# One RWKV layer on eight cores: unstacked 32-row LoRA mixes, and elementwise work placed on ScalarE and POOL

## The edit

The mixes no longer use the stack: each is a plain float32 product over the 32 rows that belong to it, and the loads, roundings and residues (split_w, split_t) fall away, as do the zeros in the tanh tile, which is now written by one activation. The fifth slice of maa_w2 comes in with decay_w2. ScalarE takes the norms of tiles 2 and 3 (first norm) and 0 and 1 (second norm), the scaling of the blends of tiles 0 and 1, the scaling of the second half's LoRA input, and the addition of the offset for the second half's r and g mixes; POOL takes the additions and products that belong to these, and the differences of tiles 0, 2 and 3 (first) and 0 and 1 (second). The multiplication of a slot by k and its scans are two steps, and the DMA of a slot and that of the v rows too; in the list each new step stands where the old one held it.

```diff
-STACKED = (range(3, len(KINDS)), range(len(KINDS)))
-
-MIX_IN = {"mix_rg": ("fWk", range(3, len(KINDS))), "mix_wkv": ("fWv", range(3))}
 VECTOR_TURNS = (2, 3)
+MIX_BY_ACT = ((1, "r"), (1, "g"))
+NORM_BY_ACT = {1: (2, 3), 2: (0, 1)}
+SHIFT_BY_POOL = {1: (0, 2, 3), 2: (0, 1)}
+BLEND_BY_ACT = (0, 1)
+LOW_BY_ACT = (1,)
+READ_BY_DVE = ()
...
+        ("turn", 1, 1), ("shift", 1, 1), ("low_rank", 0), ("mix", 0, "w", 0), ("mix", 0, "v", 0), ("mix", 0, "v", 1),
+        ("mix", 0, "w", 1), ("stats", 1, 2), ("stats", 1, 3), ("mix", 0, "k", 0), ("norm", 1, 2), ("mix", 0, "k", 1),
+        ("project", 0, 0, "v"), ("project", 0, 1, "v"), ("mix", 0, "r", 0), ("decay", 0), ("mix", 0, "g", 0),
+        ("norm", 1, 3), ("mix", 0, "r", 1), ("turn", 1, 2), ("project", 0, 2, "v"), ("project", 0, 3, "v"),
+        ("project", 0, 0, "w"), ("mix", 0, "g", 1), ("project", 0, 0, "k"), ("fade", 0, 0), ("shift", 1, 2),
+        ("fetch", 0, 0, 0), ("kv", 0, 0, 0), ("slot", 0, 0, 0), ("fetch", 0, 0, 1), ("kv", 0, 0, 1),
+        ("slot", 0, 0, 1), ("rows", 0), ("project", 0, 0, "r"), ("project", 0, 1, "r"), ("diagonal", 0),
+        ("read", 0, 0, 0), ("read", 0, 0, 1), ("project", 0, 1, "w"), ("fetch", 0, 0, 2), ("kv", 0, 0, 2),
+        ("slot", 0, 0, 2), ("turn", 1, 3), ("fetch", 0, 0, 3), ("kv", 0, 0, 3), ("slot", 0, 0, 3), ("reduce", 0, 0),
...
+            def fetch(b, g, i):
...
+            def rows(s):
+
+                b, g = divmod(s, G)
+                sp.wait_ge(v_set, G * (b + 1))
+                wait(sp, dv_set, s - 1)
+                for q in range(Q):
+                    sp.dma_start(v_rows[32 * q:32 * q + 32, s % 2, :], v_all[b][g::G, q, :]).then_inc(v_rows_in[s % 2], 16)
 
...
-            def mix(b, kind, pair):
-                n = KINDS.index(kind)
-                if n in STACKED[b]:
-                    pe.wait_ge(w_low_set, split_order.index(n) + 1)
-                    pe.wait_ge(t_both_set, b + 1)
-                    lhs, rhs = mix_w[:, n, :], t_stack[:, n, :]
-                else:
-
-                    pe.wait_ge(small_in["lora2"], 16)
-                    pe.wait_ge(t_set, n + 1)
-                    lhs, rhs = small["lora2"][:, :], t_all[:, n, :]
-                dst = bank_of(d_banks, mul_set[kind], G * b + 2 * pair + 2)
+            def mix(b, kinds, pair):
+
+                pe.wait_ge(small_in["lora2"], 16)
+                pe.wait_ge(small_in["second"], 16)
+                pe.wait_ge(t_set, b + 1)
+                if "g" in kinds:
+                    pe.wait_ge(tg_set, QUARTERS * (b + 1))
+                into = [bank_of(d_banks, *mix_read(b, kind, pair)) for kind in kinds]
                 for e in range(2):
                     c = 2 * pair + e
-                    last = nc.tensor.matmul(dst[:, N * e:N * e + N], lhs[:, P * c:P * c + P], rhs,
-                                            start=True, stop=True)
-                last.then_inc(d_full, 1)
+                    for kind, dst in zip(kinds, into):
+                        n = KINDS.index(kind)
+                        rows = slice(LORA * n, LORA * n + LORA)
+                        lhs, rhs = (small["second"][tg], tanhs[tg, :]) if kind == "g" else (small["lora2"][rows], t_all[rows, :])
+                        last = nc.tensor.matmul(dst[:, N * e:N * e + N], lhs[:, P * c:P * c + P], rhs, start=True, stop=True)
+                        if e == 1:
+                            last.then_inc(d_full, 1)
 
...
-                    pe.wait_ge(xr_set, G * n + c + 1)
+                    pe.wait_ge(*blend_done("fmaa_r", n, c))
...
+            def shift_scaled(b):
+                if b not in LOW_BY_ACT:
+                    return
+                act.wait_ge(sx_set, TILES * (b + 1))
+                for c in range(G):
+                    nc.scalar.activation(xxx[:, c, :], sx[:, c, cols(b)], ACT.Copy, scale=vec("maa_x", c))\
+                        .then_inc(xmul_set, 1)
+
+            def mix(b, kinds, pair):
+                for kind in kinds:
+                    if (b, kind) not in MIX_BY_ACT:
+                        continue
+                    act.wait_ge(d_full, d_number["mix", b, kind, pair])
+                    wait(act, {"v": v_set, "k": k_full, "r": r_set, "g": gate_set}[kind], G * b)
+                    src = ps_d[(d_number["mix", b, kind, pair] - 1) % 2]
+                    for e in range(2):
+                        c = 2 * pair + e
+                        nc.scalar.activation(mixed[kind][:, c, :], src[:, N * e:N * e + N], ACT.Identity,
+                                             bias=vec(f"maa_{kind}", c)).then_inc(offset_set[kind], 1)
+
+            def norm(k, n):
+                if n not in NORM_BY_ACT[k]:
+                    return
+                act.wait_ge(ln_mean_rs[k], NORM_BY_ACT[k].index(n) + 1)
+                if n >= 2:
+                    act.wait_ge(ln_out[k], turned(k, n - 2))
+                    if k == 1:
+                        act.wait_ge(ln_out_v, len(VECTOR_TURNS) * TILES)
+                elif k == 2:
+                    act.wait_ge(ln_out[1], turned(1, ALL - 1))
+                nc.scalar.activation(xn[k][:, n % 2, :], x_all[:, n, :], ACT.Identity, bias=mean_rs[k][:, n:n + 1],
+                                     scale=rs[k][:, n:n + 1]).then_inc(ln_norm_a[k], 1)
+
+            def blend(name, n):
+                if n not in BLEND_BY_ACT:
+                    return
+                act.wait_ge(*shifted(n))
+                wait(act, rk_set, n - 1)
+                into = {"fmaa_r": xr2, "fmaa_k": xk2}[name]
+                for c in range(G):
+                    nc.scalar.activation(into[:, n % 2, c, :], sxc[:, n % 2, c, :], ACT.Copy, scale=vec(name, c))\
+                        .then_inc(part_set[name], 1)
+
             def low_rank(b):
                 for kind in KINDS:
                     wait(act, mul_set[kind], G * b)
                 src = job()
-                if b == 0:
-                    act.wait_ge(t_zeroed, 1)
-                for n in range(len(KINDS) - 1):
-                    at = slice(LORA * n, LORA * n + LORA)
-                    nc.scalar.activation(t_all[at, n, :], src[at, 0:N], ACT.Tanh).then_inc(t_set, 1)
+                nc.scalar.activation(t_all[:, :], src[:, 0:N], ACT.Tanh).then_inc(t_set, 1)
                 src = job()
                 for t in range(QUARTERS):
                     rows = slice(LORA * t, LORA * t + LORA)
                     nc.scalar.activation(tanhs[tg, quarter(t)], src[rows, 0:N // QUARTERS], ACT.Tanh).then_inc(tg_set, 1)
-
-            def split_w(at):
-
-                n, raw, load = raw_w[at]
-                act.wait_ge(mix_in[load], 16)
-                nc.scalar.activation(mix_w[:, n, :], raw, ACT.Copy).then_inc(w_high_set, 1)
-
-            def split_t(b):
-
-                for n in STACKED[b]:
-                    if n < len(KINDS) - 1:
-                        act.wait_ge(t_set, (len(KINDS) - 1) * b + n + 1)
-                    else:
-                        act.wait_ge(tg_set, QUARTERS * (b + 1))
-                    nc.scalar.activation(t_high[rows_of[n], n // 4, :], raw_t(n), ACT.Copy)\
-                        .then_inc(t_high_set, 1)
-                for at, n in enumerate(STACKED[b]):
-                    act.wait_ge(t_high_set, splits(b - 1) + at + 1)
-                    nc.scalar.activation(t_stack[0:LORA, n, :], t_high[rows_of[n], n // 4, :], ACT.Copy)\
-                        .then_inc(t_hi_set, 1)
-                act.wait_ge(t_hi_set, splits(b))
-                act.wait_ge(t_lo_set, splits(b))
-                kinds = slice(STACKED[b][0], len(KINDS))
-                nc.scalar.activation(t_stack[2 * LORA:, kinds, :], t_stack[0:2 * LORA, kinds, :], ACT.Copy)\
-                    .then_inc(t_both_set, 1)
 
...
             def norm(k, n):
+                if n in NORM_BY_ACT[k]:
+                    return
...
-                if k == 1 and n == 0:
+                if n in SHIFT_BY_POOL[k]:
...
             def low_rank(b):
+                if b in LOW_BY_ACT:
+                    return
...
-            def split_t(b):
-                for at, n in enumerate(STACKED[b]):
-                    dve.wait_ge(t_high_set, splits(b - 1) + at + 1)
-                    high = t_high[rows_of[n], n // 4, :].bitcast(F32)
-                    nc.vector.tensor_tensor(t_stack[LORA:2 * LORA, n, :], raw_t(n), high, ALU.subtract).then_inc(t_lo_set, 1)
-
-            def mix(b, kind, pair):
-
-                if kind == "w":
-                    wait(dve, td_set, TILES * b)
-                else:
-                    wait(dve, {"v": v_set, "k": k_full, "r": r_set, "g": gate_set}[kind], G * b)
-                src = job()
-                for e in range(2):
-                    c = 2 * pair + e
-                    nc.vector.scalar_tensor_tensor(mixed[kind][:, c, :], src[:, N * e:N * e + N], vec(f"maa_{kind}", c),
-                                                   sx[:, c, cols(b)], ALU.add, ALU.mult).then_inc(mul_set[kind], 1)
```

(146 more changed lines are left out.)

202 lines of the change are left out of this document (99 added, 103 removed).

## The program it belongs to

```python
xa = _ln(x, ln1_w, ln1_b)
sx = concatenate([state1, xa[:, :-1]]) - xa
t = tanh((xa + sx * maa_x) @ maa_w1).reshape(B, L, 5, 32)
m = einsum('blfd,fdc->blfc', t, maa_w2)            # mw, mk, mv, mr, mg
xw, xk, xv, xr, xg = (xa + sx * (maa_j + m_j))      # one for each of w, k, v, r, g
w = exp(-exp(time_decay + tanh(xw @ decay_w1) @ decay_w2))
r, k, v = xr @ Wr.T, xk @ Wk.T, xv @ Wv.T           # 32 heads of 16
g = silu(xg @ Wg.T)
# for each row l: a = k_l v_l^T; out_l = r_l (faaaa * a + s); s = a + w_l * s
y = groupnorm(out) * gn_w + gn_b
x = x + (y * g) @ Wo.T
xc = _ln(x, ln2_w, ln2_b); sxc = shifted(xc) - xc
x = x + sigmoid((xc + sxc * fmaa_r) @ fWr.T) * (square(relu((xc + sxc * fmaa_k) @ fWk.T)) @ fWv.T)
```

## Baseline

| | |
|---|---|
| device time, three runs | median 282.21 us (275.12 to 283.43) |
| span of the profiled execution, slowest core | 273.0 us (all cores 268.4 to 273.0); no other time is recorded for it |
| mean granted TensorE clock, cores 0-3 and cores 4-7 | 0.867 and 0.807 |
| PE busy | 221.8 us (81%) |
| DVE busy | 206.4 us (76%) |
| POOL busy | 152.9 us (56%) |
| ACT busy | 67.7 us (25%) |

### Profiler output for the unedited kernel

The page is one execution under the profiler, slowest core; times in us unless marked ns, Lnnn a source line. Parts: engine busy times, 40 slices in busy tenths (PEclk is TensorE's granted clock), DMA queues, the critical chain, the costliest instruction groups (busy, mean ns, idle before and its releaser), DMA issues. The chain is left out here.

```text
span 273.0 us, 3177 instructions; the slowest of 8 cores (268.4 to 273.0 us)
## 1 busy us (share of the span) xinstructions
PE 221.8 (81%) x1052; PEld 138.0 (51%) x1052; DVE 206.4 (76%) x340; ACT 67.7 (25%) x166; POOL 152.9 (56%) x151
## 2 busy tenths in 40 slices
PE   6489990918969597889863987998986898899995
PEld 1357770605745274568531553654573356344944
DVE  2459628999999999993399779999999995148322
ACT  2253432102671002121210120134212104132311
POOL 1448843478857789759152884399635655413000
PEclk9999997765686666688886588688888579999999
DMA  6999045555372454001555533995540001000111
GB/s 154 297 323 342 20 113 130 137 201 205 94 182 74 110 125 96 1 2 31 127 122 131 135 130 80 225 240 151 195 199 10 2 0 38 0 0 2 38 38 39
DMA packets 9440, 31.01 MB, mean 114 GB/s; under 512 B 1168, under 2 KB 2832, under 8 KB 8400
## 3 DMA queue, kind: packets, MB, share of 16 engines
q1 hardware_dynamic: 8560, 26.26, 34.4%
q10 hardware_dynamic: 864, 4.56, 5.2%
HBM read 11.94 MB, written 1.05 MB: 48 GB/s over the span
## 5 line engine op out<-in xcount | busy, mean ns | idle before, releaser
L923 POOL TENSOR_TENSOR state<-state,pr 128x1024 f32<-128x1024 f32 x32 | 72.2, 2257 | 2.6
L783 DVE TENSOR_TENSOR state<-state,ps_k 128x1024 f32<-128x1024 f32 x32 | 38.8, 1213 | 15.5 <-DMA state<-xxx 9.4
L791 DVE TENSOR_TENSOR_SCAN state<-ps_k,carried,state 128x256 f32<-128x256 f32 x64 | 42.8, 731 | 2.0 <-DVE state L783 0.5
L791 DVE TENSOR_TENSOR_SCAN state<-ps_k,c_later,state 128x256 f32<-128x256 f32 x64 | 42.8, 732 | 0.6
L456 PE MATMUL ps_y<-state,c_later 128*32 128x256 f32 x256 | 26.7, 502 | 14.2 <-POOL state L923 12.8
L928 POOL TENSOR_TENSOR head_rs<-head_var,minus_half 128x16 f32<-128x16 f32 x8 | 23.4, 2922 | 21.6 <-ACT head_var L638 21.6
L353 PE MATMUL ps_a<-mixed_g,W_Wg 128*128 128x256 f32 x64 | 21.5, 499 | 0.0
L353 PE MATMUL ps_k<-mixed_k,W_Wk 128*128 128x256 f32 x64 | 20.3, 473 | 0.0
L471 PE MATMUL ps_f<-fin_y,c_later 128*128 128x256 f32 x16 | 8.0, 595 | 13.4 <-DVE fin_y L811 13.4
L456 PEld LDWEIGHTS ps_y<-state,c_later 128*32 128x32 f32 x256 | 5.9, 123 | 25.3 <-issue 14.4
L353 PEld LDWEIGHTS ps_a<-mixed_g,W_Wg 128*128 128x128 f32 x64 | 16.0, 256 | 4.0 <-issue 0.9
(11 more groups left out here) (104 smaller groups left out, 340.8 us busy)
## 6 DMA issues: line engine op xcount, KB each, us to landing
state<-v_first SPq DMA_DIRECT2D x16, 512.0 KB
state<-xxx SPq DMA_DIRECT2D x16, 512.0 KB
W_Wv<-in_Wv ACTq DMA_DIRECT2D x1, 1024.0 KB, 11.4
W_Wk<-in_Wk ACTq DMA_DIRECT2D x1, 1024.0 KB, 11.0
W_Wr<-in_Wr ACTq DMA_DIRECT2D x1, 1024.0 KB, 14.8
W_Wg<-in_Wg ACTq DMA_DIRECT2D x1, 1024.0 KB, 16.9
W_Wo<-in_Wo SPq DMA_DIRECT2D x1, 1024.0 KB, 9.0
W_fWr<-in_fWr SPq DMA_DIRECT2D x1, 1024.0 KB, 8.8
```

The source lines that it names most:

```text
L783: nc.vector.tensor_tensor(four, four, ps_k[par][:, 0:N].unsqueeze(1).to_broadcast([P, Q, N]), ALU.mult)\
L791: nc.vector.tensor_tensor_scan(column, ps_k[par][:, N:2 * N], column, (s0, carried)[b][:, g, i, q:q + 1], ALU.mult, ALU.add)\
L923: nc.gpsimd.tensor_tensor(before, before, pr[:, s % 2, :].unsqueeze(1).to_broadcast([P, Q, N]), ALU.mult).then_inc(rs_set, 1)
```

## A guess before measuring

VectorE was taken to bound 65 to 125 and 170 to 210 us, with TensorE the busy engine in the last 38 us. The sum was 282.2 - 22.8 + 10, about 269 us, range 258 to 280.

## Measured

Change in run time: +1.4%.

The changed kernel took 278.74 us (278.41 to 279.48). Compared like with like it is 1.0135 times the kernel before, 95% interval 1.0096 to 1.0173: slower by 1.35%, clear of the noise.

A forecast was written before the change was run, and what follows sets the result against it.

The forecast's parts named there:

- 22.8 us of work: Second half, behind 65 us: blends, r and g offset additions, tanh residues and LoRA input leave VectorE, 22.8 us together.
- about 10 us come back: Return charged against the saving: 5 us for TensorE's extra matmul records, 5 us for the ScalarE and POOL steps.
- nothing net changes at the start: Start of the kernel: it loses the splitting and gains about 2 us of matmul, so nothing net.
- cost of plain products: Mixes on TensorE: 28 stacked records become 56, 10.7 us more, of which half, 5 us, was charged.
- wait for the first v copy of the second half: VectorE between its two busy stretches: the 9.0 us wait stays, its chain of mix, projection and copy being the same.
- POOL's gain behind 65 us: POOL, which already multiplies every slot by r, gains about 10 us net of work.
- strongest counter-case: TensorE stands still for mixes and blends queued on POOL, all 10.7 us on its path: about 289 us; slower given 0.13.
- an end within 2%: Whole kernel: time within 2% of the kernel before, chance 0.19.
- a slower one: Whole kernel: a slower end than the kernel before, chance 0.13.
- 5 us for the new ScalarE and POOL steps: Mixes of r and g, LoRA input and blends pass ScalarE then POOL before TensorE starts, fixed order: 5 us charged.

## Looking back

### Why the forecast of 269 us was wrong

**What was forecast.** 22.8 us of work leaves VectorE in stages that it bounds and comes off the time one for one, about 10 us come back in TensorE and POOL, nothing net changes at the start, and the kernel ends at 269 us. It ended at 278.7 us, 1.35% slower than before. The sum started from 282.2 us, the median of three executions; the 1.35% is measured against executions of about 275 us, and from there the same sum gives 262 us. That 278.7 us lies inside the stated 258 to 280 us is the luck of that start.

**What held.** VectorE was nearly full between 65 and 125 us (58.3 of 60 us on core 2, one of the undisturbed cores, those whose mean granted clock was 0.845 or more), and the work did leave it: its busy time fell from 206.4 to 177.9 us. The cost of plain products was sized well: forecast 10.7 us of TensorE, measured 9.7 us on the profiled cores and 10.6 on core 2. The wait for the first v copy of the second half stayed as forecast (9.0 us before, 9.9 after). POOL's gain behind 65 us was sized at about 10 us and was 13.8 (115.8 to 129.7 on core 2). The forecast named as its strongest counter-case that TensorE stands still for mixes and blends that queue on POOL. TensorE did stand still, for a blend and for the LoRA input, with part of the queue on ScalarE; an end within 2% had been given 0.19, a slower one 0.13.

**The step that failed.** Two terms were wrong: that the 22.8 us come off one for one, and the 10 us of return, of which 5 us for the new ScalarE and POOL steps, with nothing net at the start. On undisturbed cores the kernel went from 271.0 to 275.1 us. So the return was 22.8 + 4.1, about 27 us. The runs name half of it:

- The LoRA input of the second half went through ScalarE and then POOL. Its difference was ready at 64.48 us, but ScalarE's scaling started at 68.96, behind a group norm's step, and POOL's addition at 72.03, behind the power of the same norm (2.92 us). TensorE waited 5.60 us and began that product 8.8 us later than before (74.35 against 65.58 us). With only that input back on VectorE the undisturbed cores took 270.2 instead of 275.1 us, 4.9 us less, and the ratio to before was 0.9993 (0.9926 to 1.0059).
- A feed-forward blend stood ahead of a group norm's centring in ScalarE's fixed order, and waited 6.41 us for POOL. TensorE in turn waited 3.71 us. With this one step moved behind the centring and nothing else changed, the undisturbed cores took 269.6 us, 5.5 us less, of which 4.6 to 5.0 lie in the stretch that the step can touch. So the place of the step in the order cost that time, not the engine that does the work.
- The 32-row mixes are followed by a granted clock of 0.50 (1.2 GHz) from 20 to 25 us, while TensorE is busy without a gap; before it was 1.00. With the same mixes over 128 rows the clock stayed at 1.00 on all eight cores and the undisturbed cores took 271.1 us, 4.0 us less. The start, forecast as "nothing net", cost 2.9 us: VectorE's first slot began at 42.9 us, not 40.0, on core 2, and at 40.2 us with 128 rows. Whether the rows or the 0.94 us pause that came with them brings the lower clock stays open.

**The main cause.** The loss lies in the moves, in the order that was kept: with the 32-row mixes alone and all moves undone the kernel took 0.9955 (0.9890 to 1.0020) of before, no slower, although the lower clock was there too (0.50 to 0.70 from 20 to 25 us on its eight cores). In a fixed order per engine, a step that now needs two slower engines one after the other holds all that is written behind it. The two holds measured above cost 4.9 and about 5 us singly, which is more than the 4.1 us that the whole change lost. They were not undone together in one kernel, so that sum isn't shown. The first hold and the clock were: with the LoRA input on VectorE and 128 rows the undisturbed cores took 264.5 us, 6.5 less than before, so the rest of the change is a gain. The Trainium skill, "TensorE: Matmul & The Clock Gate", section "Architectural detail: the array is 16× 32×32, not 1× 128×128", calls the queues of ScalarE and VectorE strictly first in, first out. The trace agrees: the centring started at 217.89 us, behind the blend of 216.44, and at 213.05 us once it stood ahead of it.

**The other half.** About 12.5 us of the 27 aren't tied to a run (27 less 4.9, 5.5 and 4.0). What the traces show of them: even with the first hold and the low clock gone, the stretch from the start of slot 7 to that of slot 16 (of the 32 pieces of the recurrence, counted from 0) took 51.9 us on core 2 against 52.7 before. VectorE was busy 43.7 us of it, before 45.1, and TensorE 46.5, before 41.0. VectorE's share near 100% was read as a bound that would yield one for one, while TensorE had about 10 us more to do. That reading fits the rows; no run took TensorE's work away to prove it.

### What to carry to other kernels

Work taken off the busiest engine is worth only what the next engine leaves free, and a step that goes through two engines in their fixed orders must be placed so that nothing urgent stands behind it in either. Before moving work, read for each new step which engine feeds it and what it will be queued behind there; here one step placed seven entries too early cost about 5 us. Compare also the granted clock where a matmul's rows shrink, not only its length.

### What was not expected of the hardware

- With 32-row mixes in place of 128-row ones TensorE's granted clock was 0.50 from 20 to 25 us, also for the projection behind them, where it was 1.00 with 128 rows. The single 32-row matmul isn't shorter: in the 128-row kernel, whose fifth mix kept its 32 rows, four records of that one took 1.12 us and four 128-row ones 1.13 us, both at the full clock. The Trainium skill, "TensorE: Matmul & The Clock Gate", section "🎯 Why this matters for your kernels", says the same of their length, and the trace agrees. Eight records of two mixes that stand in different rows do overlap: at 14 us they took 1.22 us in the changed kernel, and eight 128-row ones 1.97.
- VectorE's operation with two inputs from SBUF and one scalar can stand for nearly a whole POOL operation. In the first half of the sequence four of them over 256 columns took 1.67 us together. The four beside a POOL slot read took 3.75 us, but not evenly: three took about 0.47 us, and one, started 0.18 us behind POOL's, took 2.56 us and ended 0.27 us behind it. The two lines below show it, in the kernel with the LoRA input back on VectorE; the kernel before has the same (0.47 us the shortest, 0.48 the median, one of 2.56). The Trainium skill, "GPSIMD Engine Reference", section "1. Specifications", lists contention with VectorE instructions that have two SBUF inputs, and the trace agrees.

```profile
65.78 2.47 POOL L1026 TENSOR_TENSOR state<-state,pr 128x1024 f32<-128x1024 f32 x1
65.96 2.56 DVE L813 SCALAR_TENSOR_TENSOR xxx<-sx,c_first,ln 128x256 f32<-128x256 f32 x1
```
